# Five of twenty slot fills moved into the ring's first steps, two clears moved behind the first split

**Profiler page.** How to read it: one execution, slowest core, us unless ns; L and a number is a source line. 1 busy time by engine, 2 the same in 40 slices (tenths; PEclk the granted TensorE clock), 3 DMA queues, 4 the chain that set the end, 5 groups by cost and what they waited for, 6 DMA issues and landing times.

```text
span 320.8 us, 4778 instructions; the slowest of 8 cores (316.9 to 320.8 us)
## 1 busy us (share of the span) xinstructions
PE 295.2 (92%) x1754; PEld 168.2 (52%) x1768; DVE 195.7 (61%) x358; ACT 202.6 (63%) x374; POOL 44.7 (14%) x83
## 2 busy tenths in 40 slices
PE   7999989978999998998979899999999899989993
PEld 3455444526445565786634345443444444459993
DVE  4868694996806302343897485788888993514214
ACT  2568975894346438324477765667768799984433
POOL 0191030000003204201422610101100101000000
PEclk9998899999999999998899999999999999999889
DMA  6987403000000200044000081110100000000000
GB/s 140 337 240 17 113 0 98 0 2 0 0 0 6 94 0 1 2 137 127 0 0 0 1 258 41 20 13 2 22 4 2 2 1 3 0 2 1 2 0 16
DMA packets 11367, 13.67 MB, mean 43 GB/s; under 512 B 5192, under 2 KB 8272, under 8 KB 10960
## 3 DMA queue, kind: packets, MB, share of 16 engines
q1 hardware_dynamic: 11344, 13.37, 16.6%
HBM read 12.86 MB, written 0.46 MB: 42 GB/s over the span
## 4 chain that ended last, share of the span: by engine, by line
PE 58%; DVE 20%; ACT 13%; issue 4%; POOL 3%; DMA 1%; ACTq 0%; DVEq 0%; POOLq 0%
PE ps L796 9%; PE ps L1076 7%; PE ps L1098 6%; PE ps L1112 6%; ACT qk L1478 5%; PE ps L1181 5%; PE ps L1231 5%; PE ps L803 4%; DVE neg_m L628 3%; PE ps L1002 3%; PE ps L868 2%; PE ps L910 2%; DVE big L498 2%; DVE big L511 2%; PE ps L932 2%
## 5 line engine op out<-in xcount | busy, mean ns | idle before, releaser
L628 DVE TENSOR_REDUCE neg_m<-ps 128x1 f32<-128x1024 f32 x64 | 75.8, 1220 | 18.1 <-PE ps L1076 17.8
L1478 ACT ACTIVATE qk<-ps 128x512 f32<-128x512 f32 (+1 forms) x128 | 73.0, 600 | 17.6 <-PE ps L1098 17.0
L796 PE MATMUL ps<-we,wf 128*128 128x512 f32 x128 | 59.6, 612 | 1.2 <-ACT we L1280 1.2
L796 PEld LDWEIGHTS ps<-we,wf 128*128 128x128 f32 x128 | 24.0, 196 | 27.9 <-issue 27.0
L1098 PE MATMUL ps<-qslot,kslot 128*128 128x256 bf16 x128 | 24.4, 275 | 1.3 <-issue 1.3
L1098 PE MATMUL ps<-qk,kslot 128*128 128x256 bf16 x128 | 23.0, 275 | 0.4
L1513 ACT ACTIVATE qk<-ps,cols 128x256 f32<-128x256 f32 x32 | 12.9, 472 | 14.2 <-PE ps L1181 14.2
L1098 PEld LDWEIGHTS ps<-qslot,kslot 128*128 128x128 bf16 x128 | 10.2, 97 | 20.4 <-ACT qk L1478 8.4
L1112 PE MATMUL ps<-qk,wf 128*32 128x256 f32 x256 | 20.5, 391 | 0.0
L1076 PE MATMUL ps<-kslot,qk 128*128 128x512 bf16 x58 | 17.8, 380 | 1.7 <-DVE neg_m L628 1.1
L1076 PE MATMUL ps<-kslot,qslot 128*128 128x512 bf16 x57 | 17.4, 380 | 1.4 <-ACT kslot L1426 0.9
(11 more groups left out here) (244 smaller groups left out, 482.0 us busy)
## 6 DMA issues: line engine op xcount, KB each, us to landing
we<-in_L_ffn_We SPq DMA_DIRECT2D x2, 1024.0 KB, 7.6
wf<-in_wf SPq DMA_DIRECT2D x1, 1280.0 KB, 17.0
rot<-in_rot SPq DMA_DIRECT2D x1, 1024.0 KB, 12.6
wf<-in_wf SPq DMA_DIRECT2D x1, 1024.0 KB, 15.3
w<-in_w SPq DMA_DIRECT2D x1, 960.0 KB, 10.1
we<-in_sel_k SPq DMA_DIRECT2D x1, 768.0 KB, 5.4
we<-in_sel_q SPq DMA_DIRECT2D x1, 768.0 KB, 5.4
w<-in_w SPq DMA_DIRECT2D x1, 580.0 KB, 19.2
```

The lines of the kernel that those rows point to most:

```text
L628: v.tensor_reduce(neg_m[:, g % 2, at:at + 1], pair, AX.X, ALU.max, negate=True).then_inc(S["ring_free"], 1)
L796: ins = mm(ps[:, bank, :], wf[:, at:at + P], src[:, blk(fc)], start=fc == 0, stop=fc == FC - 1)
L1478: fn(probs_of(a, step, par * 2 * OWN, 2 * OWN), ps[:, score_bank(n), :], ACT.Exp, scale=HEAD_SCALE[a]).then_inc(S["probs_done"], 1)
```

**Timings so far.**

| what | value |
|---|---|
| median of 3 runs | 320.39 us (319.59 to 320.87) |
| profiled execution, its own time | 322.56 us |
| its span, slowest core (all cores) | 320.8 us (316.9 to 320.8) |
| PE busy | 295.2 us (92%) |
| DVE busy | 195.7 us (61%) |
| ACT busy | 202.6 us (63%) |
| POOL busy | 44.7 us (14%) |
| mean granted TensorE clock, two dies | 0.971 and 0.991 |

**Task.**

```python
# second layer, attention of the feed-forward part (first in the ring)
q = split_heads(x @ Wq); k = split_heads(x @ Wk); v = split_heads(x @ Wv)
scores = jnp.einsum('bhqd,bhkd->bhqk', q, k) / jnp.sqrt(jnp.float32(HD))
attn_w = jax.nn.softmax(scores, axis=-1)
ctx = jnp.einsum('bhqk,bhkd->bhqd', attn_w, v)
# second layer, convolved attention (second in the ring), q, k, v in bfloat16
xs = conv(x); xs = xs + xs @ pe_w.T
qkv = xs @ qkv_w.T
attn = jax.nn.softmax(jnp.einsum('bhqd,bhkd->bhqk', q, k) / scale, axis=-1)
o = jnp.einsum('bhqk,bhkd->bhqd', attn, v)
```

**Change tried.** Five fills (the last group's) leave the stretch ahead of the loop and stand beside steps 0 to 4, in PSUM bank 6; the wait ahead of the loop is for 15 kept slots, not 20. The convolution's projections move from steps 2 to 6 to steps 5 to 9, and the transpose of the core's own rows from 9 to 11. GpSimd clears the second attention's values and query slots after the first split of maxima. SP issues the expert weights and the stores of the convolution behind the second turn, and the first loads of its slots behind the third. One wait of the sums on the cleared values is gone.

```diff
@@ -59,10 +59,12 @@
     SLOTS += [("k", s, u) for u in (2 * _g, 2 * _g + 1) for s in range(2)] + [("q", 0, _g)]
 SLOTS_OF = [3, 10, 15, 20]
 FIRST_PAIRS = 5
+RING_FILLS = 5
 
 
 AHEAD = 11
-FILLS = (1, 1, 1, 1, 1, 1, 1, 4, 1, 2, 1, 2)
+FILLS = (1, 1, 1, 1, 1, 1, 1, 3, 0, 1, 1, 0)
+UNFILLED = len(SLOTS) - RING_FILLS
 TWO_PEAKS = (0, 1, 3, 7, 12, 17, 22, 27)
 TURN_AFTER, TURN_BEFORE = 3, 4
 HEAD_SCALE = (1.0 / math.sqrt(HD), 1.0 / 2.828125)
@@ -356,7 +358,7 @@
 
         def slot_bank(i):
 
-            return (2, 3)[i % 2] if i < FIRST_SLOTS else (4, 7)[i % 2]
+            return (2, 3)[i % 2] if i < FIRST_SLOTS else (4, 7)[i % 2] if i < UNFILLED else 6
 
         def probs_of(a, step, at, width):
             if a == 0:
@@ -714,7 +716,7 @@
                 v.tensor_tensor(acc, o1_tok, ps[:, 6, OWN:2 * OWN], ALU.add).then_inc(S["acc_ready"], 1)
                 dve.wait_ge(S["acc_ready"], 1)
 
-            beside = {9: (add_bias,),
+            beside = {11: (add_bias,),
                       36: (lambda: heads_out(0),), 45: (expert_norm,), 47: (expert_normed,), 49: (keep_out1,),
                       51: (route_start,), 53: (route_probs, lambda: route_best(3, 4)),
                       54: (lambda: route_best(5, 6), route_difference), 56: (route_gates,), 58: (keep_gates,),
@@ -992,7 +994,7 @@
                 for i in range(first, end):
                     kind, s, u = SLOTS[i]
                     if i >= 2:
-                        pe.wait_ge(S["slots_kept"], i - 1)
+                        pe.wait_ge(S["slots_kept"], i if i > UNFILLED else i - 1)
                     bank = slot_bank(i)
                     if kind == "k":
                         pe.wait_ge(landed["sel_k"], 16)
@@ -1025,6 +1027,7 @@
                 if s:
                     pe.wait_ge(S["bk_kept"], 1)
                 else:
+                    pe.wait_ge(S["slots_kept"], len(SLOTS))
                     pe.wait_ge(S["fold_kept"], 1)
                 mm(ps[:, 6, :], qkv(1), y_t[:, blk(s)], start=True, stop=True).then_inc(S["bk_ready"], 1)
 
@@ -1106,7 +1109,6 @@
                     pe.wait_ge(S["o_kept"], g)
                 if s == 0 and g % GROUPS == 0:
                     pe.wait_ge(S["lv_kept" if a == 0 else "bv_kept"], 2)
-                    pe.wait_ge(S["values_set"], 2)
                 pe.wait_ge(S["probs_done"], 2 * step + 2)
                 for i in range(GH):
                     ins = mm(ps[VW * i:VW * (i + 1), 7, 0:OWN], va[a][:, s, GH * (g % GROUPS) + i, :],
@@ -1160,8 +1162,9 @@
                     ins = nc.tensor.transpose(ps[:, 6, tile(j)], x3_own[:, tile(j)], ident)
                 ins.then_inc(S["own_t_psum"], 1)
 
-            steps = ((2, lambda: conv_keys(0)), (3, lambda: conv_keys(1)), (4, lambda: conv_values(0)),
-                     (5, lambda: conv_values(1)), (6, conv_queries), (9, turn_own), (36, lambda: gather(0)), (39, lambda: project(0, "o", "wo_ready")),
+            steps = (*((n, lambda n=n: fill_slots(UNFILLED + n, UNFILLED + n + 1)) for n in range(RING_FILLS)),
+                     (5, lambda: conv_keys(0)), (6, lambda: conv_keys(1)), (7, lambda: conv_values(0)),
+                     (8, lambda: conv_values(1)), (9, conv_queries), (11, turn_own), (36, lambda: gather(0)), (39, lambda: project(0, "o", "wo_ready")),
                      (49, turn_out1), (51, route), (58, turn_gates), (60, gated_bias),
                      *((UP_AT[n], lambda n=n: up(n // FC, n % FC // 2, (n % 2,))) for n in range(len(UP_AT))))
             beside = {t: [step for at, step in steps if at == t] for t, _ in steps}
@@ -1195,7 +1198,7 @@
                 fill_slots(filled, filled + FILLS[i])
                 filled += FILLS[i]
             pe.wait_ge(S["lv_kept"], 2)
-            pe.wait_ge(S["slots_kept"], len(SLOTS))
+            pe.wait_ge(S["slots_kept"], UNFILLED)
             for par in range(2):
                 key_scores(0, 0, par)
             for g in range(ALL_G):
@@ -1449,7 +1452,7 @@
             fill_slots(0, FIRST_SLOTS)
             values(1)
             fn(warm, eps0, ACT.Exp)
-            fill_slots(FIRST_SLOTS, len(SLOTS))
+            fill_slots(FIRST_SLOTS, UNFILLED)
 
 
             def conv_keys(s):
@@ -1488,8 +1491,9 @@
                 act.wait_ge(S["route_sum"], n)
                 fn(dst, src, ACT.Exp).then_inc(S["route_exp"], 1)
 
-            beside = {2: lambda: conv_keys(0), 3: lambda: conv_keys(1), 4: lambda: conv_values(0),
-                      5: lambda: conv_values(1), 6: conv_queries,
+            beside = {**{n: lambda n=n: fill_slots(UNFILLED + n, UNFILLED + n + 1) for n in range(RING_FILLS)},
+                      5: lambda: conv_keys(0), 6: lambda: conv_keys(1), 7: lambda: conv_values(0),
+                      8: lambda: conv_values(1), 9: conv_queries,
                       53: lambda: route_exp(1, tk[:, 2, :], tk[:, 0, :]),
                       56: lambda: route_exp(2, tk[:, 10, 0:OT], tk[:, 9, 0:OT])}
 
@@ -1562,13 +1566,12 @@
             g.memset(va[0], 1.0).then_inc(S["values_set"], 1)
             inverse_root(1, "m_var", 2, EPS0, "m_rs")
             inverse_root(0, "l_var", 1, EPS0, "l_rs")
-            pool.wait_ge(S["av_ready"], KT)
-            pool.wait_ge(S["conv_scaled"], 1)
-            g.memset(va[1], 1.0).then_inc(S["values_set"], 1)
-
-            pool.wait_ge(S["m2_ready"], BLOCKS)
-            pool.wait_ge(S["conv_scaled"], 2)
-            g.memset(words(qslot[1]), 0.0).then_inc(S["slots_set"], 1)
+
+            def clear_conv():
+                pool.wait_ge(S["av_ready"], KT)
+                g.memset(va[1], 1.0).then_inc(S["values_set"], 1)
+                pool.wait_ge(S["m2_ready"], BLOCKS)
+                g.memset(words(qslot[1]), 0.0).then_inc(S["slots_set"], 1)
 
 
             chunk = lambda j: x_tok[:, j * OWN:(j + 1) * OWN]
@@ -1599,6 +1602,7 @@
             for n in range(ALL_G):
                 split(n)
                 if n == 0:
+                    clear_conv()
                     own_rows()
                 if n == ALL_G - 1:
                     inverse_root(0, "o_var", 1, EPS1, "o_rs", OT)
@@ -1683,14 +1687,13 @@
                     sp.dma_start(qslot[g // GROUPS][at:at + PARTS, par * PAIRS + u:par * PAIRS + u + 2, :].rearrange(
                         "p u (k q) -> p (u k) q", q=P), m_t[par * PARTS * GH:(par + 1) * PARTS * GH, g % 2, :]
                         ).then_inc(m_loaded[g], 16)
-                if g == 0:
+                if g == 1:
                     sp.wait_ge(S["slots_kept"], len(SLOTS))
                     load_first_layers(0)
                     load_second_layers(half)
-                if g == 1:
                     store_conv()
+                elif g == 2:
                     load_conv(0)
-                elif g == 2:
                     load_conv(1)
                 elif g == 3:
                     load_conv(2)
```

**Forecast.** TensorE was taken to set the pace where the change acts, so only its waits could be won. Sum: 320.39 - 0.2 - 0.2 - 0.55 + 0.3, about 319.7 us, range 317.9 to 321.3.

**Outcome.** Faster: a run takes 0.59% less time than it did.

The changed kernel takes 318.53 us (median) against 320.40 us before on the same chips: 0.9941 of it, with a 95% interval from 0.9921 to 0.9961, so 1.9 us less. (The first gather is the first matmul that collects the heads' sums of the first attention, beside step 36 of the loop.)

The account below looks back on a forecast made before the run.

Parts of the forecast that it names:

- TensorE sets the pace in the loop's first steps: Loop's first steps: TensorE busy 24.79 of 25.00 us, so five moved fills, about 3.3 us, come back in steps 0 to 4.
- The waits won ahead of the loop and in the steps with two peaks: TensorE's waits: 0.2 us won of the 1.33 us wait before the loop, 0.2 us in the two steps with two peaks.
- VectorE's cast will take about 0.25 us once GpSimd's clear is gone: Setup: cast of 256 elements falls from 1.20 to about 0.25 us; about 0.55 of 0.95 us reach the ring.
- The first loads of the second, convolved attention's slots come late: Convolution's first loads, now behind the third turn, have hardly any slack before the first convolved peak; 0.3 us lost.
- at the worst 2 us: Strongest way to a slower kernel: loads land some 2 us late, the ring stalls at the first convolved peak, 322.0 us.

**Why the forecast had the way right and the size short.**

The forecast was 319.7 us, from 317.9 to 321.3; the kernel takes 318.53 us, inside that range, but the gain is 1.9 us where 0.7 was forecast, and the larger chance, 0.52, stood on a change within 0.5% where the measured one is 0.59% (0.39 to 0.79). **The main cause of the measured gain is the move of GpSimd's clear away from VectorE's cast, not the move of the fills.** With the clears alone moved, the kernel took 318.66 us against 320.79 us (a ratio of 0.9945 over the executions, beside 0.9941 for the whole change); with the fills alone moved, 320.17 us (0.9995, no difference to be measured). The fills (the matmuls that lay queries and keys into their slots) do bring something on a typical core: the median core spans 317.5 us before, 317.1 with the fills alone, 316.2 with the clears alone and 315.4 with both. In the time of the slowest core most of that is lost again, as the last point below tells.

- *TensorE sets the pace in the loop's first steps, and what moves there is paid in full.* Right: it was busy for 24.79 of 25 us before and for 25.00 of 25 after. The moved fills brought the loop's start forward by 3.41 us, and they made its steps up to the third turn (the transpose of a group's maxima) 2.83 us longer.
- *The waits won ahead of the loop and in the steps with two peaks (a peak is two score matmuls and a maximum) are worth 0.4 us.* The stretches of the fills gained 0.78 us: 0.20 before the first turn, 3.41 up to the loop, less 2.83. Part of the rest is the transpose of the core's own rows, which was not in the sum: it left a step where it cost 0.37 us on the chain and now stands behind the third turn, where the stretch up to the first gather stayed at 40.86 us on the cores that do not wait for loads. Without it about 0.41 us are left for the waits. That is an estimate from the traces; no run moved the transpose alone. At the 0.65 us that a fill of keys took on the chain before, five fills are 3.25 us, which would put 0.36 of the 0.41 us ahead of the loop and next to nothing in the steps with two peaks; so the sum of the two terms came out, and their division did not.
- *VectorE's cast will take about 0.25 us once GpSimd's clear is gone, and 0.55 of the saved 0.95 us will reach the first peak, since ScalarE's next keys then limit.* This is the term that was sized wrongly. The cast takes 0.29 us. On the core that was read, one at the lower clock, it took 1.20 us, but on cores at the full clock 1.68, so 1.39 us were to be had; and ScalarE's copy of the keys ends at 159.13 us, in time for VectorE, which starts its next operation on them at 159.16, right behind the one before. Of the 1.39 us, 1.29 reach the first peak on every core at the full clock: the stretch ahead of it fell from 8.08 to 6.79 us.
- *Of the setup, the sum held this cast alone.* Here a step was missing. With the clear in its old place the granted clock of TensorE fell to half on some cores as the first peaks began, which cost 1.6 to 1.7 us: on 4 of 24 profiled cores, and on none of 24 with the clear moved. As the time is that of the slowest of eight cores, this goes with a gain of the clears alone that is 1.3 us on the median core (317.5 to 316.2) and more on the slowest (319.0 to 316.8 by the medians, 318.7 to 316.9 by the means). That the late cast makes the clock fall is argued from these counts and not shown. In the 4 us ahead of the first peak TensorE was busy for the same 1.62 us on cores that kept their clock and on cores that lost it (2.63 with the clear moved), and with the clear cut into four it was busy for more, 2.16 us, while late cores were no fewer (12 of 64, against 17 of 200 before). What decides it stays open.
- *The first loads of the second, convolved attention's slots come late and take 0.3 us off; at the worst 2 us.* Right in kind and size: the stretch from the third turn to the first gather, with the first convolved peak in it, grew by nothing on the even cores and by 0.53 to 0.59 us on the odd ones, whose SP needs longer to issue each load (0.45 us against 0.32). With the loads put back ahead of the third turn's DMA the kernel took 318.02 us.

That the time came out within the range owes something to luck: the stretches of the fills and the cast both gained about twice what was counted, the fills in part by a transpose that was not in the sum, and late cores became fewer, which was not in it either. All three fell on the same side, and the range happened to reach 1.8 us below the forecast.

The clear holds the cast as one instruction holds another, not by sharing. Cut into four clears, it let the cast in behind the third, 0.9 us before the fourth ended, and the fourth then took 1.09 us where the others took 0.95. The Trainium skill states it in "SBUF — State Buffer", section "Who interferes with whom": a copy or cast of VectorE in a two-port mode and a GpSimd operation contend for one pair of ports, the first to issue has it for its whole length, and the other blocks fully. This case's trace agrees: 0.29 us without the clear, 1.68 behind a clear of 3.51 us that started 1.97 us earlier, 0.90 behind quarters of 0.95 us. The mode of the cast is not in the trace.

**What to carry to other kernels.**

A short operation that takes several times its usual length is worth a look at what the neighbouring engine had in flight when it started: here moving that gained more than reordering the engine that seemed to bound the kernel. Work that is moved within an engine's full stretch only shifts the stretch; count the waits on both sides of the move, and look at where it pushes the loads. And with a metric that is the slowest of eight cores, read several cores, since the gain on one and the gain in the time can differ in either direction: the moved clears brought 1.3 us on the median core and more in the time, the fills on top of them 0.8 us on the median core (316.2 to 315.4) and 0.1 in the time (318.66 to 318.53), until the loads were put back.

**What the runs showed of the hardware that was not expected.**

A cast of 128 x 256 elements from float32 to bfloat16 took 0.29 us alone and up to 1.69 us behind a GpSimd clear, while the scalar-tensor-tensor operations of VectorE that ran beside the same clear kept their 0.75 us, and the maxima beside the moved clear kept 1.2 us each. The granted clock of TensorE fell to half (1.2 of 2.4 GHz) for 3.4 us on 4 of 24 profiled cores just as the first peaks began, in the middle of the kernel, and on none of 24 in the kernels where two GpSimd clears stand later. A fall of the same length stands between 45.6 and 51.4 us on 19 of all 48 profiled cores, ahead of all that the change touches, and on none of the eight of the changed kernel's execution. SP's issues of the small loads of the convolved slots took 0.32 us each on cores 0, 2, 4 and 6 and 0.45 us on cores 1, 3, 5 and 7 (medians), in the kernel before, the changed one and the one with the loads sooner alike; in the changed kernel the last of the first eight is issued 0.78 us later behind the third turn on the odd cores (6.32 us against 5.54), which fits that only they lose time at the first convolved peak.
